# A GNN and FFN layer: the last 39 residual tiles added in DRAM by accumulating DMAs instead of load, add and store

### Which function is being tuned?

```python
# x: 10000 x 1024 f32; graph of 10000 self loops and 2500 more edges; FFN width 64
def reference(x, src, dst, W, b, ln_g, ln_b, w1, w2):
    x1 = x + gnn(layernorm(x), stack([src, dst]), W, b)     # linear, then normed sum over neighbours
    h = layernorm(layernorm(x1)) * ln_g + ln_b              # the FFN's own norm has gain and shift
    h = gelu(quant_int8(h) @ ternary(w1).T)                 # quant_int8: scale from the 0.995 quantile of |h|
    return x1 + quant_int8(h) @ ternary(w2).T               # 10000 x 64 times 64 x 1024, f32 out
```

### What does the change do?

x1 is now written straight to the rows of the output tensor. Resident tiles are done as before, but stored by the SyncE queue. A tile that is not resident is no longer loaded: ScalarE copies o_po times the scale from PSUM into a slot of o_x, and a DMA issued by GpSimd adds the slot to the rows of the output in DRAM. A slot is reused when its adding DMA has landed. TensorE reuses the PSUM tiles of u = 2, 3 when ScalarE's copy is done. The last turns keep the mix of resident and other tiles.

```diff
-    x1_dram, h2_dram = dram("x1_rows", (N, D)), dram("h2_rows", (N, D))
+    x1_dram, h2_dram = out, dram("h2_rows", (N, D))
...
-            def slot_of(n, a, u):
-
-                j = 2 * n + a
-                if tail(j):
-                    return u, MIXED // 2 + j - MIXED
-                return (2 * a + u - 2, n) if u >= 2 else None
-
-            def rows_at(n, a, u):
-                where = slot_of(n, a, u)
-                if where:
-                    return xb[:, where[0], :]
+            def resident(n, a, u):
                 return xres[:, bass.ds(4 * n + 2 * a + u, 1), :].rearrange("p a d -> p (a d)")
 
...
                 @block.sync
                 def _(sp):
-                    def load(n, a, u):
-                        where = slot_of(n, a, u)
-                        if where:
-                            slot, before = where
-                            rows, src = rows_of(2 * n + a, u)
-                            after(sp, sd[slot], 16 * before)
-                            sp.dma_start(xb[0:rows, slot, :], x1_dram[src, :]).then_inc(ld[slot], 16)
-
-                    turns_over(sp, load)
+                    def store(n, a, u):
+                        j = 2 * n + a
+                        if u < 2:
+                            sp.wait_ge(s_o, 2 * j + (u + 1))
+                            rows, dst = rows_of(j, u)
+                            sp.dma_start(out[dst, :], resident(n, a, u)[0:rows, :]).then_inc(sr, 16)
+
+                    turns_over(sp, store)
+                    sp.wait_ge(sr, 16 * RES)
 
                 @block.scalar
                 def _(act):
-                    def store(n, a, u):
-                        j = 2 * n + a
-                        act.wait_ge(s_o, 4 * j + (u + 1))
-                        rows, dst = rows_of(j, u)
-                        where = slot_of(n, a, u)
-                        act.dma_start(out[dst, :], rows_at(n, a, u)[0:rows, :]).then_inc(sd[where[0]] if where else sr, 16)
-
-                    turns_over(act, store)
-                    act.wait_ge(sr, 16 * RES)
-                    tiles = [slot_of(k // 8, k // 4 % 2, k % 4) for k in range(TILES)]
+                    def scaled(n, a, u):
+                        j, slot = 2 * n + a, 2 * a + u - 2
+                        if u >= 2:
+                            act.wait_ge(s_m, 4 * j + (u + 1))
+                            after(act, sd[slot], 16 * n)
+                            nc.scalar.activation(xb[:, slot, :], po[u][:, :], ACT.Copy, scale=kap[:, 5:6]).then_inc(s_n, 1)
+
+                    turns_over(act, scaled)
+
+                @block.gpsimd
+                def _(pool):
+                    def add(n, a, u):
+                        j, slot = 2 * n + a, 2 * a + u - 2
+                        if u >= 2:
+                            pool.wait_ge(s_n, 2 * j + (u - 1))
+                            rows, dst = rows_of(j, u)
+                            pool.dma_start(out[dst, :], xb[0:rows, slot, :], accum_op=ALU.add).then_inc(sd[slot], 16)
+
+                    turns_over(pool, add)
                     for slot in range(4):
-                        act.wait_ge(sd[slot], 16 * len([w for w in tiles if w and w[0] == slot]))
+                        pool.wait_ge(sd[slot], 16 * len([k for k in range(TILES) if k % 4 >= 2 and k // 4 % 2 * 2 + k % 4 - 2 == slot]))
 
                 @block.tensor
                 def _(pe):
                     def step(n, a, u):
                         j, h = 2 * n + a, u // 2
                         pe.wait_ge(s_q, 2 * j + h + 1)
-                        after(pe, s_o, 4 * j + u - 3)
+                        if u < 2:
+                            after(pe, s_o, 2 * j + u - 1)
+                        else:
+                            after(pe, s_n, 2 * j + u - 3)
...
-                        dve.wait_ge(s_m, 4 * j + (u + 1))
-                        where = slot_of(n, a, u)
-                        if where:
-                            dve.wait_ge(ld[where[0]], 16 * where[1] + 16)
-                        x = rows_at(n, a, u)
-                        v.scalar_tensor_tensor(out=x, in0=po[u][:, :], scalar=kap[:, 5:6], in1=x,
-                                               op0=ALU.mult, op1=ALU.add).then_inc(s_o, 1)
+                        if u < 2:
+                            dve.wait_ge(s_m, 4 * j + (u + 1))
+                            x = resident(n, a, u)
+                            v.scalar_tensor_tensor(out=x, in0=po[u][:, :], scalar=kap[:, 5:6], in1=x,
+                                                   op0=ALU.mult, op1=ALU.add).then_inc(s_o, 1)
```

More of the change, by code:

```diff
@@ L1539, in build @@
             po = [ps(c, f"o_po{i}", [P, D]) for i in range(4)]
-            ld = [sem(c, f"o_loaded{i}") for i in range(4)]
             MIXED = RES // 2
-            TURNS = -(-TILES // 4)
-            assert RES % 4 == 0
+            assert RES % 4 == 0 and 2 * RES >= TILES
             sr = sem(c, "o_resident_stored")
             sd = [sem(c, f"o_stored{i}") for i in range(4)]
-            s_q, s_m, s_o, s_dve = (sem(c, "o_" + n) for n in ("q_ready", "multiplied", "out_ready", "dve_steps"))
-            def tail(j):
-                return isinstance(j, int) and j >= MIXED
+            s_q, s_m, s_o, s_n, s_dve = (sem(c, "o_" + n) for n in (
+                "q_ready", "multiplied", "resident_ready", "addend_ready", "dve_steps"))
             def pair_of(j, h):
-                return 2 * j + h if tail(j) else j + MIXED * h
+                return j + MIXED * h
             def tile_of(j, u):
```

### Where does the old version spend its time?

The page is one execution under the profiler, slowest core; times in us unless marked ns, Lnnn a source line. Parts: engine busy times, 40 slices in busy tenths (PEclk is TensorE's granted clock), DMA queues, the critical chain, the costliest instruction groups (busy, mean ns, idle before and its releaser), DMA issues. The chain is left out here.

```text
span 1538.5 us, 25109 instructions
## 1 busy us (share of the span) xinstructions
PE 1158.3 (75%) x7548; PEld 637.3 (41%) x7548; DVE 1322.7 (86%) x2706; ACT 736.8 (48%) x969; POOL 681.4 (44%) x388
## 2 busy tenths in 40 slices
PE   0314996989999999999999999999970488413222
PEld 0313552545555555555555555555530376300000
DVE  8995676999989999989998888988966899778887
ACT  5304451656566665666656666566630499400000
POOL 3662451555655656556566565655540133100000
PEclk9857998999999999999999999999995699755555
DMA  4002240444444444444444444444313499689999
GB/s 153 1 1 96 101 165 24 144 140 140 150 156 154 167 136 150 162 156 159 136 150 162 148 167 136 150 148 150 127 71 112 142 374 378 255 356 367 418 418 382
DMA packets 78554, 273.15 MB, mean 178 GB/s; under 512 B 12052, under 2 KB 12052, under 8 KB 78516
## 3 DMA queue, kind: packets, MB, share of 16 engines
q1 hardware_dynamic: 60212, 210.74, 38.6%
q10 hardware_dynamic: 11264, 40.97, 6.5%
q0 software_dynamic: 7040, 21.00, 4.4%
HBM read 149.74 MB, written 122.92 MB: 177 GB/s over the span
## 5 line engine op out<-in xcount | busy, mean ns | idle before, releaser
L802 PE MATMUL prod<-Whi,yhi 128*128 128x512 f16 x1264 | 376.7, 380 | 0.0
L802 PE MATMUL prod<-Wlo,yhi 128*128 128x512 f16 x1264 | 376.2, 379 | 0.0
L802 PE MATMUL prod<-Whi,ylo 128*128 128x512 f16 x1264 | 376.2, 379 | 0.0
L678 POOL TENSOR_TENSOR hs<-hs,lng 128x1024 f32<-128x1024 f32 x79 | 189.1, 2394 | 102.6 <-ACT hs L732 101.8
L672 POOL TENSOR_TENSOR zglo<-zg,zghi 128x1024 f16<-128x1024 f32 x40 | 85.3, 2132 | 283.4 <-ACT zghi L707 267.3
L680 POOL TENSOR_TENSOR hs<-hs,lnb 128x1024 f32<-128x1024 f32 x79 | 188.6, 2387 | 6.2
L802 PEld LDWEIGHTS prod<-Wlo,yhi 128*128 128x128 f16 x1264 | 123.7, 98 | 149.5 <-issue 0.6
L802 PEld LDWEIGHTS prod<-Whi,ylo 128*128 128x128 f16 x1264 | 123.6, 98 | 149.2
L786 PE MATMUL zT<-ident,z 128*128 128x128 f32 x632 | 152.9, 285 | 28.3 <-ACT z L697 26.5
L802 PEld LDWEIGHTS prod<-Whi,yhi 128*128 128x128 f16 x1264 | 120.0, 98 | 129.4 <-issue 0.2
L855 DVE SCALAR_TENSOR_TENSOR mask<-vs,brk 128x1024 f32<-128x1024 f32 (+1 forms) x75 | 150.8, 2010 | 1.9 <-ACT vs L741 1.9
(11 more groups left out here) (254 smaller groups left out, 2060.1 us busy)
## 6 DMA issues: line engine op xcount, KB each, us to landing
xs<-in_x SPq DMA_DIRECT2D x78, 512.0 KB, 4.5
x_rows<-x SPq DMA_DIRECT2D x78, 512.0 KB, 2.9
h_rows<-hs SPq DMA_DIRECT2D x78, 512.0 KB, 4.4
h_in<-h_rows SPq DMA_DIRECT2D x78, 512.0 KB, 5.1
x_resident<-x_rows SPq DMA_DIRECT2D x40, 512.0 KB, 14.2
out_rows<-x_resident ACTq DMA_DIRECT2D x40, 512.0 KB, 5.8
o_x<-x_rows SPq DMA_DIRECT2D x38, 512.0 KB, 6.6
out_rows<-o_x ACTq DMA_DIRECT2D x38, 512.0 KB, 6.6
```

The costliest lines, as they stand in the source:

```text
L678: nc.gpsimd.tensor_tensor(hs[:, b.slot, :], hs[:, b.slot, :], lng[:, :], ALU.mult).then_inc(S["h1_ready"], 1)
L802: last = nc.tensor.matmul(prod[t.odd][:, hh], y[:, t.odd, dd], W[:, d, hh], start=(d == 0 and y is yhi and W is Whi), stop=(d == DC - 1 an ...
```

### What were the times without the change?

| | |
|---|---|
| time, median of 3 runs | 1539.39 us (1538.77 to 1541.1) |
| profiled execution, its own time | 1540.2 us |
| its span | 1538.5 us |
| VectorE busy | 1322.7 us (86%) |
| TensorE busy | 1158.3 us (75%) |
| ScalarE / GpSimd busy | 736.8 / 681.4 us |
| moved by DMA in the whole span | 273.15 MB |

### What was expected?

The prediction took the DMA engines to bound the last stage: 118 transfers, 148 us, before and after with an add as two, plus some 3 us for the later first transfer, giving 1543 us, eight times in ten 1496 to 1592.

### Did it help?

New time over old: 1.0044, so close to no change.

The changed kernel took 1547.74 us (median of 6, 1547.01 to 1550.68) against 1541.18 us of the kernel before in the same comparison: ratio 1.0044, 95% interval 1.0031 to 1.0056. It is slower by 0.44%, some 6.6 us.

A forecast was written before the change was run, and what follows sets the result against it.

The forecast's parts named there:

- What bounds the stage: Last stage, about 1386 to 1538 us: the 16 DMA engines bound it, share 1.02 to 1.03; VectorE, busy 20.5 of 25 us, does not.
- ScalarE's copies: Last stage: ScalarE, idle there, takes over 39 scaled copies, off the path; no time was put on them.
- The price of an add: Last stage, 39 adding stores: each costs two transfers of 1.25 us, so 118 transfers, 148 us, as before.
- The rival price of one transfer: Last stage: overlapping reads and writes make an add cost one transfer; 79 transfers, 99 us, kernel near 1490 us; own chance not given.
- the software queue: Adding transfers of the last stage: software-made descriptors may cost a little; no number given.
- The first transfer: Start of the last stage: it must wait for the first tile, where loads start at once; some 3 us more.

### Why was the prediction right?

The forecast was 1543 us, likeliest slower or level, range 1496 to 1592; the kernel took 1547.74 us, 0.44% slower.

**Main cause.** An accumulating transfer of a 128 x 1024 f32 tile from SBUF into DRAM takes the DMA engines about as long as the load and the store that it replaces. So the last stage, bound by these engines, does not get shorter, and two idle stretches of the engines that the change adds, at the start and at the end, make the kernel slower. With the add taken off the same transfers (x1 is then missing in these 39 tiles), the kernel took 1499.55 us in one run. With the final waits moved off GpSimd it took 1544.26 us, and with the first four tiles loaded early besides, 1542.85 us, against 1541.62 us of the kernel before.

**What bounds the stage.** The step said: the DMA engines, and not VectorE. It held. Their share was 1.02 to 1.03 before and 1.06 after, a round of eight tiles took 15.2 us in both, and VectorE's busy time fell from 20.5 to some 12 or 13 us in 25 without a gain. ScalarE's copies, which the prediction put off the path, do stand in the chain of waits, 1.12 us in each round; with the DMA engines full that added nothing to the round.

**The price of an add.** The step took two plain transfers, 2.5 us, as the likeliest of one, two and three, with no row for it: a well placed guess and not a reading, and the prediction gave slower no more than 0.53. It held: 2.5 us, from the round of 15.22 us with four adds and four stores, and 10.4 us with eight plain stores. By share of the 16 engines an add takes 61.2 / 29.8 = 2.05 times the same bytes sent plain over the same queue, and next to the adds the plain stores take somewhat more themselves (33.6% against 31.4%). The single packets give 327 ns against 159 ns, 2.06 times. The rival price of one transfer gave 1490 us; the kernel without the adding took 1499.55 us. That sum had no term for the idle start and the idle end, which this kernel has too: the DMA share is 0.01 in its first 4 us and 0.00 in its last.

The Trainium skill (Collectives: The Full Stack, The bandwidth ceiling) puts the cost of an add in a DMA down to its two source reads and gives 62.28 GB/s for a collective that copies against 32.35 GB/s for one that adds, 1.93 times. The runs, on another kind of transfer, agree in size, with 1.93 to 2.06 by the readings above. That reading twice is the reason no run here shows, since each lets only the whole transfer be timed.

**Is it the software queue?** The step granted it "a little" and put no number. A plain transfer over it cost what one over the hardware queue costs: 29.8% of the engines for 19.99 MB against 31.4% for 20.97 MB. The Trainium skill (DMA: Bandwidth & Descriptors, Issuing engines are not separate DMA queues) says that transfers of all issuers run on the same 16 engines; this agrees, the sum of both queues being the limit at a share of 1.03 and 416 GB/s.

**The first transfer.** The step put 3 us for its later start, since a stage without loads has nothing to move before its first product. The engines lost 5.9 us at the start against 2.1 us before, 3.8 us. How much of that reaches the end is less: giving the loads back to the first four tiles gained 1.4 us in the medians and 2.1 us between the profiled stages, as some of it was lost again where the adds take over.

**What the sum left out.** The end. The last 4 us of the changed kernel are empty (DMA share 0.01), 4.0 us lost against 1.5 us before. Of them 3.24 us belong to GpSimd's closing step, which follows its wait for the last add. With these waits on ScalarE that step overlaps with the transfers and the kernel took 1544.26 us, 3.5 us less by the medians of two comparisons, 2.2 us less between the profiled stages. So the end costs as much as the start or more, and the prediction has no term for it. It forecast 3.6 us more than the 1539.39 us it started from, and 6.6 us more were measured; that 1543 us came as close as 4.7 us owes something to luck, since errors offset each other: the start was put too high (3 us against 1.4 to 2.1), the software queue at "a little" where it costs nothing, and the end at nothing.

**What is left.** With the last waits on ScalarE and the first four tiles loaded, the kernel stays 0.1% slower, interval 0.01% to 0.18%: the 35 adds that remain are no cheaper than the loads and stores they replace. Keeping x1 in the rows of the output costs nothing by itself (1540.81 against 1541.62 us, ratio 0.9995, interval 0.9987 to 1.0004). The profiled stages took 153.2 us before, 153.7 us with x1 moved, 158.1 us in the changed kernel, 155.9 us with the waits moved, and 153.8 us with both. So the two ends make up 4.3 of the 4.9 us by which the stage grew, one execution of each kernel. The other 1.7 us of the 6.6 us between the medians are not located. They are within what the start of the stage varied by, 1385.3 to 1388.7 us in the profiled executions, of changed and unchanged kernels alike.

### What carries over to other kernels?

Price a transfer by the time it takes the DMA engines and not by the bytes that the profile counts: an add into DRAM counts its tile once and took 1.9 to 2.1 times the engine time of a plain one, so here, where the DMA engines are full, it replaced a load and a store at no gain. It takes work off VectorE, here 49.9 us, which gained nothing in a stage that VectorE did not bound. When transfers are moved to another engine's queue, look at both ends of the stage: whether something can be moved before the first result, and which engine makes the last wait.

### What did the runs show of the hardware?

- After its last wait GpSimd took 3.24 us to close in the changed kernel, with nothing else busy. With the wait on ScalarE its closing step began 10.9 us before the last byte and ended 1.2 us after it, and the program ended 1.4 us after it.
- A packet of 4096 bytes from SBUF to DRAM took 327 ns with an add and 159 ns without over the same software queue; a plain packet of the hardware queue took 173 ns beside the adds and 159 ns beside plain stores.
- A profile's landing time says little of a queue's own latency: from issue to landing the same tile of the same queue took 13.4 us with the adds and 8.4 us without.
- The count of GB/s fell from 418 to 275 at a DMA share that was not lower (1.06), so the share and not the GB/s shows whether the engines are full.
